# Attention scores as passes over exact high and low parts in the rounded fp32 format

## The diff under test

Before, q and k are fp32 and a score is one fp32 matmul. After, ScalarE writes each product with the weights twice: once in the rounded fp32 format (the high part) and once in fp32, and GpSimd subtracts one from the other to get the low part. Transfers between partitions then stack the parts in row groups of 32: `qa` holds q high over q low, `qb` q low over q high, `kb` k high over k low. The scores are a pass with `qa` and a pass with `qb`, in the same PSUM bank. The maxima, which a row of the fp32 matmul carried, are split into a high and a low part by GpSimd, turned by TensorE as before, copied by ScalarE to `mM`, and come off the turned scores in a third pass with a matrix of one and minus one. VectorE's subtraction into q goes. The work on later blocks moves to other steps (`fetch_steps`, `TURN`, `QK`, `VAL`), and q and k have 8 buffers each where they had 12. The diff, cut to its core; left out are places in memory for this and for the stage behind, and the waits that follow from them:

```diff
-    return {4: [("p_x", b)], 6: [("p_gather", b, 0)], 8: [("p_gather", b, 1)], 11: [("p_blend", b, 0)],
-            12: [("p_gather", b, 2)], 14: [("p_blend", b, 1)], 15: [("p_gather", b, 3)], 18: [("p_blend", b, 2)],
-            22: [("p_blend", b, 3)], 23: [("p_keep", b)]}
-
-
-
-TURN, QK, VAL, FT, FO = (0, 1), (4, 6, 8, 12), (14, 16), (13, 15, 21, 23), (20, 22, 28, 30)
+    return {16: [("p_x", b)], 18: [("p_gather", b, 0)], 20: [("p_gather", b, 1)], 23: [("p_blend", b, 0)],
+            24: [("p_gather", b, 2)], 26: [("p_blend", b, 1)], 27: [("p_gather", b, 3)], 30: [("p_blend", b, 2)],
+            34: [("p_blend", b, 3)], 35: [("p_keep", b)]}
+
+
+
+TURN, QK, VAL, FT, FO = (12, 14), (16, 24, 32, 40), (36, 38), (13, 15, 21, 23), (20, 22, 28, 30)
...
-    if b + 2 < NB:
-        more.update({TURN[c]: [("p_turn", b + 2, c)] for c in range(2)})
-        more.update({QK[g]: [("p_qk", b + 2, g)] for g in range(G4)})
-        more.update({VAL[u]: [("p_v", b + 2, u)] for u in range(2)})
+    for x in (b + 2, b + 1):
+        if 0 < x < NB:
+            steps = {TURN[c]: [("p_turn", x, c)] for c in range(2)}
+            steps.update({QK[g]: [("p_qk", x, g)] for g in range(G4)})
+            steps.update({VAL[u]: [("p_v", x, u)] for u in range(2)})
+            more.update({s % SLOTS: part for s, part in steps.items() if s // SLOTS == b + 2 - x})
...
-            q, u = k.q2.of((b, g)), k.k2.take((b, g), at("m_ST", b, g, NT - 1, 1), at("m_ST", b, g, NT - 1, 0))
-            w.wait_ge(at("m_qkc", b, g), u.room)
+            qa, qb, kb = k.qa.of((b, g)), k.qb.of((b, g)), k.kb.of((b, g))
+            low, high = [slice(32 * j, 32 * j + 16) for j in range(4)], [slice(32 * j + 16, 32 * j + 32) for j in range(4)]
+            w.wait_ge(at("m_qkc", b, g), at("m_kl", b, g), at("m_ql", b, g))
             for j in range(4):
-                sp.dma_start(u.ap[32 * j:32 * j + 16, :], q.ap[32 * j + 16:32 * j + 32, :]).then_inc(*did(f"d_k{u.i}", b, g, j))
+                sp.dma_start(bits(kb)[low[j], :], bits(qa)[high[j], :]).then_inc(*did(f"d_kh{kb.i}", b, g, j))
+            for j in range(4):
+                sp.dma_start(bits(qb)[high[j], :], bits(qa)[low[j], :]).then_inc(*did(f"d_qh{qb.i}", b, g, j))
+            w.wait_ge(at(f"d_kh{kb.i}", b, g, 3))
+            for j in range(4):
+                sp.dma_start(bits(qa)[high[j], :], bits(qb)[low[j], :]).then_inc(*did(f"d_ql{qa.i}", b, g, j))
...
             b, g, t, half = key
-            ring, q, kk = score_ring(k, b), k.q2.of((b, g)), k.k2.of((b, g))
-            m = ring.take((b, g, t, half), at("m_max", b, g, t, half))
-            w.wait_ge(at("m_qkc", b, g), at(f"d_k{kk.i}", b, g, 3), m.room)
             if b == 0 and half == 0:
-                w.wait_ge(ring.take((b, g, t, 1), at("m_max", b, g, t, 1)).room)
-            for i in range(2):
-                j = 2 * half + i
-                x = pe.matmul(m.ap[:, i, :], band(q.ap, j)[:, t * P:(t + 1) * P], band(kk.ap, j), start=True, stop=True,
-                              tile_position=(32 * j, 0))
-            x.then_inc(*did("m_S", b, g, t, half))
+                scores(k, pe, w, [(0, g, t, 0), (0, g, t, 1)], [])
...
-            w.wait_ge(at("m_max", b, g, NT - 1, 1), m.room)
+            w.wait_ge(at("m_split", b, g), m.room)
...
-            if b == NB - 1 and half:
-                k.qE.take((b, g, kt, 1), at("m_exp", b, g, kt, 1))
-                w.wait_ge(k.qE.take((b, g, kt, 0), at("m_exp", b, g, kt, 0)).room)
-            m, q, kk = k.qE.take((b, g, kt, half), at("m_exp", b, g, kt, half)), k.q2.of((b, g)), k.k2.of((b, g))
-            w.wait_ge(at("m_less", b, g), m.room)
-            for i in range(2):
-                j = 2 * half + i
-                x = pe.matmul(m.ap[:, i, :], band(kk.ap, j)[:, kt * P:(kt + 1) * P], band(q.ap, j), start=True, stop=True,
-                              tile_position=(32 * j, 0))
-            x.then_inc(*did("m_ST", b, g, kt, half))
+            if b < NB - 1:
+                scores(k, pe, w, [(b + 1, g, kt, 1 - half)], [(b, g, kt, half)])
+            elif half:
+                scores(k, pe, w, [], [(b, g, kt, 1), (b, g, kt, 0)])
...
+def scores(k, pe, w, tops, turned):
+
+
+    did, last = k.c.did, {}
+    for b, g, t, half in turned:
+        w.wait_ge(at("m_less", b, g), at("m_one", 0), k.qE.take((b, g, t, half), at("m_exp", b, g, t, half)).room)
+    for b, g, t, half in tops:
+        qa, qb, kb = k.qa.of((b, g)), k.qb.of((b, g)), k.kb.of((b, g))
+        m = score_ring(k, b).take((b, g, t, half), at("m_max", b, g, t, half))
+        w.wait_ge(at(f"d_kh{kb.i}", b, g, 3), at(f"d_qh{qb.i}", b, g, 3), at(f"d_ql{qa.i}", b, g, 3), m.room)
+    for p, ring in enumerate((k.qa, k.qb)):
+        for b, g, t, half in turned:
+            m, q, kb = k.qE.of((b, g, t, half)), ring.of((b, g)), k.kb.of((b, g))
+            for i in range(2):
+                j = 2 * half + i
+                pe.matmul(m.ap[:, i, :], band(kb.ap, j)[:, t * P:(t + 1) * P], band(q.ap, j), start=(p == 0), stop=False,
+                          tile_position=(32 * j, 0))
+        for b, g, t, half in tops:
+            m, q, kb = score_ring(k, b).of((b, g, t, half)), ring.of((b, g)), k.kb.of((b, g))
+            for i in range(2):
+                j = 2 * half + i
+                x = pe.matmul(m.ap[:, i, :], band(q.ap, j)[:, t * P:(t + 1) * P], band(kb.ap, j), start=(p == 0), stop=(p == 1),
+                              tile_position=(32 * j, 0))
+            if p:
+                x.then_inc(*did("m_S", b, g, t, half))
+    for b, g, t, half in turned:
+        m, less = k.qE.of((b, g, t, half)), k.mM.of((b, g))
+        for i in range(2):
+            j = 2 * half + i
+            x = pe.matmul(m.ap[:, i, :], band(k.mone, j), band(less.ap, j), start=False, stop=True, tile_position=(32 * j, 0))
+        x.then_inc(*did("m_ST", b, g, t, half))
...
-        elif step == "m_neg":
-            b, g = key
-            q = k.q2.of((b, g)).ap
-            w.wait_ge(at("m_mT", b, g))
-            dv.tensor_tensor(q[:, :], q[:, :], one_bank(neg_ring(k, b, g).of(("neg", b, g)).ap), ALU.subtract).then_inc(*did("m_less", b, g))
...
-            for i in range(12):
-                ac.activation(k.k2.cells[i].ap[:, :], k.mbqk[:, G4 + 1:G4 + 2].broadcast_to([P, S]), ACT.Copy).then_inc(*did("m_k0", i))
+            ac.activation(k.mone[:, :], k.mbqk[:, G4 + 1:G4 + 2].broadcast_to([P, P]), ACT.Copy).then_inc(*did("m_one", 0))
...
-            u = k.q2.take((b, g), at("m_ST", b, g, NT - 1, 1), at("m_ST", b, g, NT - 1, 0))
-            w.wait_ge(at("m_qk", b, g), at("m_bq", 0), u.room)
-            ac.activation(u.ap[:, :], one_bank(prep_ring(k, b).of(("qk", b, g)).ap), ACT.Identity, bias=k.mbq[:, g:g + 1],
-                          scale=k.mbqk[:, G4:G4 + 1]).then_inc(*did("m_qkc", b, g))
+            m = one_bank(prep_ring(k, "qk", b, g).of(("qk", b, g)).ap)
+            z, qa = k.zq.take((b, g), at("m_kl", b, g), at("m_ql", b, g)), k.qa.take((b, g), *scored(b, g))
+            w.wait_ge(at("m_qk", b, g), at("m_bq", 0), qa.room)
+            ac.activation(qa.ap[:, :], m, ACT.Identity, bias=k.mbq[:, g:g + 1], scale=k.mbqk[:, G4:G4 + 1]).then_inc(*did("m_qh", b, g))
+            w.wait_ge(z.room)
+            ac.activation(z.ap[:, :], m, ACT.Identity, bias=k.mbq[:, g:g + 1], scale=k.mbqk[:, G4:G4 + 1]).then_inc(*did("m_qkc", b, g))
+        elif step == "m_neg":
+            b, g = key
+            less = k.mM.take((b, g), *scored(b, g))
+            w.wait_ge(at("m_mT", b, g), less.room)
+            ac.activation(less.ap[:, :], one_bank(neg_ring(k, b, g).of(("neg", b, g)).ap), ACT.Copy).then_inc(*did("m_less", b, g))
...
+        elif step == "p_qk":
+            b, g = key
+            z, qa = k.zq.of((b, g)), k.qa.of((b, g))
+            kb, qb = k.kb.take((b, g), *scored(b, g)), k.qb.take((b, g), *scored(b, g))
+            w.wait_ge(at("m_qkc", b, g), at("m_qh", b, g), kb.room)
+            po.tensor_tensor(kb.ap[:, :], z.ap[:, :], bits(qa), ALU.subtract).then_inc(*did("m_kl", b, g))
+            w.wait_ge(qb.room)
+            po.tensor_tensor(qb.ap[:, :], z.ap[:, :], bits(qa), ALU.subtract).then_inc(*did("m_ql", b, g))
+        elif step == "m_neg":
+            b, g = key
+            most = k.mmx.of((b, g)).ap.rearrange("p t (j r) -> p t j r", j=4)
+            w.wait_ge(at("m_max", b, g, NT - 1, 0), at("m_max", b, g, NT - 1, 1))
+            po.tensor_scalar(most[:, :, :, 0].bitcast(F32R), most[:, :, :, 2], -1.0, None, ALU.mult).then_inc(*did("m_top", b, g))
+            w.wait_ge(at("m_top", b, g))
+            po.tensor_tensor(most[:, :, :, 1], most[:, :, :, 2], most[:, :, :, 0], ALU.add).then_inc(*did("m_split", b, g))
...
-    rows = np.stack([np.where(place < 16, 0.25, 1.0), place == 16], 1).astype(np.float32)
+    rows = np.stack([np.where(place < 16, 0.25, 1.0), (place == 0) * 1.0 - (place == 1)], 1).astype(np.float32)
```

(100 more changed lines are left out.)

## The computation

```python
def _mha(x, wi, bi, wo, bo):
    B, S, D = x.shape                       # 8, 512, 256
    hd = D // NHEAD                         # 16 heads of 16
    qkv = x @ wi.T + bi
    q, k, v = jnp.split(qkv, 3, axis=-1)
    def heads(t):
        return t.reshape(B, S, NHEAD, hd).transpose(0, 2, 1, 3)
    q, k, v = (heads(q), heads(k), heads(v))
    scores = jnp.einsum('bhqd,bhkd->bhqk', q, k) / jnp.sqrt(jnp.asarray(hd, x.dtype))
    attn = jax.nn.softmax(scores, axis=-1)
    o = jnp.einsum('bhqk,bhkd->bhqd', attn, v)
    o = o.transpose(0, 2, 1, 3).reshape(B, S, D)
    return o @ wo.T + bo
```

## The kernel as it stood

| what | before |
|---|---|
| time, median of 3 | 2409.2 us (2408.01 to 2421.03) |
| the profiled execution's own time | 2426.92 us |
| its span | 2425.1 us |
| PE busy | 2068.3 us (85%) |
| DVE busy | 1531.2 us (63%) |
| ACT busy | 1160.6 us (48%) |
| POOL busy | 1065.5 us (44%) |
| granted TensorE clock, mean | 0.949 |

### One profiled run, no edit

The page is one execution under the profiler, slowest core; times in us unless marked ns, Lnnn a source line. Parts: engine busy times, 40 slices in busy tenths (PEclk is TensorE's granted clock), DMA queues, the critical chain, the costliest instruction groups (busy, mean ns, idle before and its releaser), DMA issues.

```text
span 2425.1 us, 33728 instructions
## 1 busy us (share of the span) xinstructions
PE 2068.3 (85%) x11536; PEld 1118.1 (46%) x11536; DVE 1531.2 (63%) x3276; ACT 1160.6 (48%) x2719; POOL 1065.5 (44%) x840
## 2 busy tenths in 40 slices
PE   7999999989899999875568976889999998874996
PEld 4555555556555555542345853323333332232664
DVE  3347767686868676857825546667666766244665
ACT  4576666666666666632112431455555544530111
POOL 2007566574848474753754532003122211035675
PEclk9999999999999999988789988899999999986999
DMA  7315443425100000013133742111111150212222
GB/s 249 115 53 185 145 147 109 145 90 181 57 24 5 15 1 18 1 50 106 61 131 125 219 134 74 40 34 55 40 46 49 35 195 15 68 36 92 77 85 68
DMA packets 175730, 204.61 MB, mean 84 GB/s; under 512 B 19305, under 2 KB 157417, under 8 KB 175306
## 3 DMA queue, kind: packets, MB, share of 16 engines
q1 hardware_dynamic: 124442, 121.75, 15.7%
q0 software_dynamic: 16752, 45.84, 6.2%
q10 hardware_dynamic: 34368, 34.87, 4.3%
HBM read 83.75 MB, written 114.46 MB: 82 GB/s over the span
## 4 chain that ended last, share of the span: by engine, by line
PE 58%; DVE 14%; ACT 9%; POOL 9%; issue 6%; another core or an unknown queue 3%; DMA 1%; SPq 1%; POOLq 0%; DVEq 0%; ACTq 0%
PE ps L1883 11%; POOL prod L849 7%; ACT m_pt L2042 6%; PE ps L581 4%; PE ps L608 4%; PE ps L567 3%; PE ps L592 3%; PE ps L618 3%; PE ps L1897 3%; DVE sc L861 3%; DVE pb L732 3%; PE ps L1305 2%; PE ps L1841 2%; PE ps L2252 2%
## 5 line engine op out<-in xcount | busy, mean ns | idle before, releaser
L1974 DVE TENSOR_REDUCE m_mx<-ps 128x2 f32<-128x1024 f32 x256 | 311.6, 1224 | 171.9 <-PE ps L1862 168.6
L732 DVE CUSTOM_DVE_ANT_0 pb<-ps,bias,snl 128x128 f32<-128x128 f32 (+3 forms) x512 | 260.3, 546 | 228.7 <-PE ps L581 225.9
L2042 ACT ACTIVATE m_pt<-ps 128x1024 f32<-128x1024 f32 x256 | 260.3, 1023 | 288.8 <-PE ps L1883 288.8
L849 POOL TENSOR_TENSOR prod<-qs,kvs 128x1024 f32<-128x1024 f32 x120 | 283.5, 2391 | 174.3 <-issue 133.0
L849 POOL TENSOR_TENSOR prod<-sc,kvs 128x1024 f32<-128x1024 f32 x120 | 280.5, 2371 | 102.3 <-ACT sc L967 86.7
L1883 PE MATMUL ps<-m_q,m_k 32*128 32x512 f32 x1024 | 274.1, 647 | 50.8 <-ACT m_pt L2042 39.8
L927 ACT ACTIVATE pb<-pb,mst 128x129 f32<-128x129 f32 (+3 forms) x512 | 283.3, 559 | 21.4 <-DVE mst L732 19.4
L1862 PE MATMUL ps<-m_k,m_q 32*128 32x512 f32 x1024 | 276.5, 661 | 8.8 <-DVE m_mx L1974 7.7
L581 PE MATMUL ps<-kz,qT 64*128 64x128 f32 (+3 forms) x1024 | 185.5, 441 | 0.0
L2061 POOL DMA_INDIRECT m_yg<-ye_scratch,e_pos x64 | 63.1, 986 | 270.3 <-DVE m_x L1962 233.1
L592 PE MATMUL ps<-ident,pb 128*128 128x128 f32 x1280 | 179.9, 280 | 0.6 <-DVE mst L732 0.4
(11 more groups left out here) (330 smaller groups left out, 3846.5 us busy)
## 6 DMA issues: line engine op xcount, KB each, us to landing
xh_scratch<-zt SPq DMA_DIRECT2D x43, 768.0 KB, 8.1
xe_scratch<-zt ACTq DMA_DIRECT2D x32, 1024.0 KB, 4.6
ye_scratch<-e_ys SPq DMA_DIRECT2D x36, 256.0 KB
hw_w<-in_w SPq DMA_DIRECT2D x16, 512.0 KB, 6.2
xin<-in_x SPq DMA_DIRECT2D x8, 512.0 KB
y_scratch<-e_y SPq DMA_DIRECT2D x8, 512.0 KB
m_x<-y_scratch SPq DMA_DIRECT2D x8, 512.0 KB, 4.0
x1c_scratch<-e_x SPq DMA_DIRECT2D x8, 512.0 KB
```

Of the source, the lines that this page charges most:

```text
L732: dv.tensor_tensor_reduce(pb.ap[:, j, SEG[t]:SEG[t] + n], rS.of(("S", b, p, t, j)).ap[:, 0:n], k.bias[:, h, CAUSAL[t]:CAUSAL[t + 1]], -1.0 ...
L849: e.tensor_tensor(out, one, two, ALU.mult).then_inc(*k.c.did(*product_done(step, b, t, u)))
L1974: dv.tensor_reduce(x.ap[:, t, 64 * half:64 * half + 64].rearrange("p (i r) -> p i r", i=2)[:, :, 16], score_ring(k, b).of((b, g, t, half)) ...
L2042: ac.activation(p.ap[:, 2 * half:2 * half + 2, :], k.qE.of((b, g, kt, half)).ap, ACT.Exp).then_inc(*did("m_exp", b, g, kt, half))
```

## Measured

Slower: a run takes 3.2% more time than it did.

The kernel takes 2487.8 us (median of 8 runs, 2479.9 to 2496.7) where the one before takes 2411.2 us (8 runs): 76.6 us more, a ratio of 1.0317 with a 95% interval of 1.0293 to 1.034. It is slower, by about six times the 12 us that were forecast.

A forecast was written before the change was run, and what follows sets the result against it. It took the matmul phase to count in every step of the turned scores. Terms of -55, -4, +50, +5 and +20 less 5 us were summed as about +12 us, to 2424 us, range 2370 to 2500.

The forecast's parts named there:

- faster passes: Turned-score steps: three rounded-format passes take 0.9 us for 1.17, -55 us in some 224 steps, about -4 in the last block.
- the groups' preparation: Second ScalarE eviction and two GpSimd subtractions ahead of the maxima's split: 1.9 us for each of 26 groups, +50 us.
- 20 less 5 at the start: Stage's start: 48 transfers, some 30 us, ahead of block 1's fetch, +20 us, less 5 for work moved out of the first period.
- longer transfers: Transfers behind the groups' preparation take longer: some +5 us.
- the forecast's best case: Strongest way to the other side: GpSimd work hides and only the passes count, 2375 us; faster was given 0.33.
- work moved out of the first period: At the stage's start, work leaving the first period takes 5 us off the +20 us.
- The second eviction: A second ScalarE eviction sits ahead of an exponential, part of the 1.9 us for each of 26 groups.
- passes at fp32's rate: If the rounded format streams at fp32's rate of a record, three passes take 1.6 us; the kernel ends near 2510 us.

## Afterwards

### Why the prediction was right in direction and wrong in size

The forecast was 12 us slower; it was 76.6 us slower (2411.2 to 2487.8 us, ratio 1.0317, 1.0293 to 1.034). The main cause is order, not work: **in three places an engine or a queue stood behind work that the change had put ahead of it.** With the split of the maxima moved from GpSimd to VectorE, block 1's fetch put ahead of block 0's transfers, and the weight loads spread out, the kernel with all of the change's work took 2409.9 us, 0.9995 (0.998 to 1.001) of the kernel before. Moved alone, the split brought about 40 us and the fetch about 16; the loads, which were not moved alone, have the 21 us that are left.

The step that failed is the balance of the sum: 59 us saved by faster passes against 50 for the groups' preparation, 20 less 5 at the start and 5 for longer transfers. The saving was counted too large (-55 us in 224 steps, by rows some -37), the clock had no term at all (about 17 us), and the longer transfers were put at 5 us where block 5 alone lost 20. With such waits hidden the forecast's best case was 2375 us; with the three gone the kernel came out level with the one before. The measured time lies within the stated range of 2370 to 2500 us by the range's width and not by the sum, which is luck.

- **The sum itself.** The terms as they stand, -59, +50, +5 and +15, make +11; on the 2409.2 us known then that is 2420, not 2424.
- **The passes.** The step "a pass in the rounded format streams like bf16, so the matmul phase falls by 0.25 us in 224 steps, -55 us" was right in kind and too large. From the first pass to the exponential takes 1.01 us where it took 1.17, and a step that only the exponential bounds takes 2.08 us for 2.25. By these rows it is some -37 us (0.165 times 224), an estimate. Three passes with their lead-in were put at 0.9 us, a tenth too short. The Trainium skill's page "FP8 and Floating Point Precision" (section "TensorE Precision Notes") says that true FP32 is four passes through the array. The records agree: an fp32 matmul of 512 columns is two of them, 0.43 us apart from start to start in the projections before (1696.03 to 1696.46), and a pass after is one of 0.23 us (1814.94 to 1815.17), nearly 4 to 1.
- **The groups.** The step "1.9 us for each of 26 groups, +50 us" came near in size: TensorE waited 47.5 us for the split in 24 groups of blocks 0 to 5. In 18 of them it was as the forecast had it: GpSimd was free, did the two subtractions of 1.3 us (measured: 1.28) and then the split, and TensorE waited 22.3 us in all, 1.25 to 1.27 us in 17 of them. What it did not have is the other six, 25.1 us: in the fourth groups of blocks 1 to 4 two gathers stand ahead of the subtractions (3.05 to 4.40 us each), and twice in block 5 bias adds that wait for loads (7.4 and 4.0 us). TensorE could do nothing else, since the transposes were next in its order. It counted as the price of the work what was the price of its place: with the same split on VectorE the waits were gone and the time fell to 2447.5 us, 40 us less.
- **The clock was left out.** Before, the granted clock was 1.00 in blocks 0 to 5, which is the level of 2.4 GHz. After, it was 0.93 and 0.88: behind a standstill of 4.40 us the passes ran at the 1.2 GHz level (0.62 us for 0.40) for some 6.5 us. With the split moved, TensorE's busy time in blocks 0 to 4 fell from 364.4 to 347.8 us for the same records, at 0.97. So about 17 of the 76.6 us are the clock in these blocks, a consequence of the waits.
- **The transfers.** "+5 us for the longer transfers" missed block 5, which lost 20.0 us; in blocks 0 to 4 TensorE shows no wait of its own for them. In block 5 the last stage's weights share the queue; with 12 transfers for each group where there were 4 they come out later (the last 61.6 us into the block where it was 43.4), and small loads behind them land late. GpSimd's bias adds wait for these, so that 11.4 us of the waits for the split are here. With the split on VectorE the wait passes from GpSimd to VectorE (19.8 us) and from there to TensorE (17.3 us). With the loads spread over five blocks block 5 took 75.0 us, less than the 79.3 before.
- **The start.** "+20 less 5" was the right mechanism; it measured 24.1 us. The 48 transfers took 30.5 us, as forecast. The fetch ahead of the transfers gave 20.2 us back (104.1 to 83.8 us from the first transposes to the first exponential, and 16 us of the median). The 5 us of work moved out of the first period do not show; no run took them apart.
- **The second eviction.** It was named as a part of the groups' price, some 0.8 us a group, 20 us in all. On VectorE instead of ScalarE it brought 6 us, 2409.9 to 2403.6, near the noise; the profile gives 0.44 us a group.
- **The other side.** The forecast's best case (GpSimd's work hides, 2375 us) was not reached even with the three things moved. Its other, passes at fp32's rate, was put near 2510 us, and that is near the time by luck: the passes are fast. It also counts the passes alone; 1.6 us for 1.17 in 224 steps, with the other terms of the sum kept, is some 2575 us.

Not settled: where the saving of the passes went. With the three things moved, the third group of blocks 0 to 4 is 2.7 to 5.5 us dearer than before (25.0 us for 19.5 in block 3), while that of block 5 takes 18.6; at block 5's time the five groups would be 24.5 us shorter together, an estimate. Once in each of blocks 0 to 4 ScalarE and VectorE stand idle until the same instant (in block 3 for 3.8 and 2.4 us). Both wait there for TensorE alone, whose signals come 2.1 to 2.5 us after the ends that the profile gives its matmuls, and within 3 us the clock falls. The profile names no work of this stage as the reason, and no run took this apart.

### What to carry to other kernels

A faster matmul phase is worth only what the helpers around it let through. Before work is given to an engine with much idle time, list what that engine has ahead of it in its own order, and what these wait for; a busy share of 44% for GpSimd said nothing of the 7.4 us that TensorE would wait for one small split there. The same goes for a queue: more small transfers on it are paid by the load behind them, far from the place of the change.

### What was not expected of the hardware

A wait of TensorE can cost more than its length: after 4.40 us without matmuls the next 6.5 us ran at half the clock. Even a short one can: of 17 waits of 1.25 to 1.27 us in blocks 0 to 5, eight had passes of 0.62 us right behind them and nine passes of 0.39; the runs do not show what parts them. Before, with no wait over 1.1 us, the clock was 1.00 in blocks 0 to 5. The Trainium skill's page "TensorE: Matmul & The Clock Gate" (section "What's actually happening") gives 1.2 GHz for a cold array and 2.4 GHz for a busy one. The trace agrees: passes start 0.42 us apart at the one (1783.52 to 1783.94) and 0.23 at the other. Placing the same split four steps later in every engine's order made the kernel 78 us slower still: a later place is not a safer one when the engine's own queue has a waiting instruction there.
